# Routing 20 token blocks during attention, expert weights in dead buffers, and cell weights read with the adjacency

### What does this kernel compute?

```python
h = _layernorm(x)
edge_output = _gru_cell(node_adj_norm @ h, h, edge_Wih, ...)
node_output = _gru_cell(mean of the 3 _gat_head's, h, node_Wih, ...)
x = x + de[:, None] * edge_output + dn[:, None] * node_output
x1 = _layernorm(x)
x2 = x1 + causal_attention(_rmsnorm(x1, ln1_w)) @ wo.T
flat = _rmsnorm(x2, ln2_w)
probs = softmax(flat @ router_w.T)
tp, ti = top_k(probs, 2)                    # normed to a sum of 1
for e in range(8):
    hh = _silu(flat @ w1[e].T) * (flat @ w3[e].T)
    out = out + weights[:, e:e + 1] * (hh @ w2[e].T)
x = x + x2 + out
```

### What does the change do?

The shares become 20 and 6 blocks. For the first share, scaling, transposes, logits, choice (`choose`) and places (`place`) become tasks of attention's steps, from the start of chunk 5 on, and GpSimd scatters it within attention; `route` is cut into these two generators, whose operations stay the same. The second share is routed between the tiles of the expert loop. Gathers of the first share are added from tile 53 on (before: tile 49), and the sum of the two residual inputs moves into the loop. The expert weights are read in attention, into buffers that are no longer used there. The cells' weights are read at the start of the adjacency product, and the cells release their slots one step earlier. The diff, cut:

```diff
-SHARES = [(0, 16), (16, NB - 16)]
+SHARES = [(0, 20), (20, NB - 20)]
+EARLY = 5
 SPAN = [TOPK * nb + NE - 1 for _, nb in SHARES]
 TILES = sum(SPAN)
 BATCHES = [(n, min(4, end - n), k) for k, end in enumerate((SPAN[0], TILES)) for n in range(end - SPAN[k], end, 4)]
+EXTRA = {0: ("turn", EARLY), 1: ("turn", EARLY + 1), 2: ("logits", 1), 6: ("rank", 1)}
+BANK0 = [x for g in range(len(BATCHES)) for x in ([("take", 0)] if g == 0 else []) +
+         ([("take", g + 1)] if g + 1 < len(BATCHES) else []) + ([EXTRA[g]] if g in EXTRA else [])]
 ...
+            for g, kind in enumerate(("edge", "node")):
+                for dst, name in ((T["wi"], "_WihT"), (T["wh"], "_WhhT"), (T["bi"], "_bih"), (T["bh"], "_bhh")):
+                    sp.dma_start(dst[:, g, :], t[kind + name]).then_inc(T["s_gw"], 16)
 ...
             sp.dma_start(X, t["x"].rearrange("(b p) c -> p b c", p=P)).then_inc(s_in, 16)
-            for g, kind in enumerate(("edge", "node")):
-                sp.dma_start(wi[:, g, :], t[kind + "_WihT"]).then_inc(s_in, 16)
-                sp.dma_start(wh[:, g, :], t[kind + "_WhhT"]).then_inc(s_in, 16)
-                sp.dma_start(bi[:, g, :], t[kind + "_bih"]).then_inc(s_in, 16)
-                sp.dma_start(bh[:, g, :], t[kind + "_bhh"]).then_inc(s_in, 16)
-            sp.wait_ge(s_in, 16 * NIN)
+            sp.wait_ge(s_in, 16)
 
         @block.tensor
         def _(pe):
-            pe.wait_ge(s_in, 16 * NIN)
+            pe.wait_ge(s_gw, 16 * 8)
 ...
+                    v.wait_ge(s_pre, 2 * m + 2)
+                    v.sem_inc(s_slot, 1)
                     v.wait_ge(s_cand, m + 1)
-                    v.sem_inc(s_slot, 1)
 ...
-        sq = r = tile("sq", [P, NB, C])
+        sq = r = T["R"]
 ...
+    for c in range(EARLY):
+        tasks[first[EARLY] + 3 + c][2].append(("turn", c))
+    tasks[first[EARLY] + 9][0].append(("logits", 0))
+    tasks[first[EARLY] + 17][0].append(("rank", 0))
 ...
+            for dst, name in ((E["ln"], "ln2"), (E["rw"], "routerT"), (E["tie"], "tie"), (E["plan"], "plan")):
+                sp.dma_start(dst[:], t[name]).then_inc(E["s_in"], 16)
             sp.wait_ge(s_in, 16)
+            for g in range(len(GROUPS) - 1):
+                sp.wait_ge(T["s_stack"][g], 16 * STACK_DMAS)
+            sp.dma_start(E["w1"], t["w1T"]).then_inc(E["s_w"], 16)
+            sp.dma_start(E["w3"], t["w3T"]).then_inc(E["s_w"], 16)
+            sp.wait_ge(s_mr, number["row", len(QCH) - 1] + 1)
+            for i, (r0, rows) in enumerate(HTILES):
+                sp.dma_start(E["w2"][0:rows, :, i, :], t["w2T"][r0:r0 + rows]).then_inc(E["s_w"], 16)
 ...
+            g.wait_ge(T["s_clear"], 16 * len(SHARES))
+            scatter(g, T, E, 0)
 ...
+                elif what[0] == "turn":
+                    b0, nb = QCH[what[1]]
+                    pe.wait_ge(E["s_r"], what[1] + 1)
+                    for i in range(nb):
+                        m = pe.transpose(bank[:, i * P:(i + 1) * P], T["R"][:, b0 + i, :], T["eye"][:])
+                elif what[0] == "logits":
+                    b0, nb = SHARES[0]
+                    pe.wait_ge(s_mr, number["turn", EARLY - 1] + 1)
+                    for i in range(nb):
+                        m = pe.matmul(bank[:, i * NE:(i + 1) * NE], T["HT"][:, (b0 + i) * P:(b0 + i + 1) * P],
+                                      E["rw"][:], start=True, stop=True)
+                elif what[0] == "rank":
+                    b0, nb = SHARES[0]
+                    chosen = E["selb"][:, b0:b0 + nb, :].rearrange("p b e -> p (b e)")
+                    pe.wait_ge(E["s_sel"], 1)
+                    for i, w in enumerate((T["tri"], T["oneb"])):
+                        m = pe.matmul(bank[:, i * nb * NE:(i + 1) * nb * NE], w[:], chosen, start=True, stop=True)
 ...
+                if n == first[EARLY] + 1:
+                    a.wait_ge(s_sq, EARLY)
+                    a.activation(E["ms"][:, 0:nb], T["squares"][:, 0:nb], ACT.Sqrt, bias=T["eps"][:, 1:2],
+                                 scale=1.0 / C).then_inc(E["s_rt"], 1)
+                if n == first[EARLY] + 10:
+                    a.wait_ge(E["s_ex"], 1)
+                    a.activation(E["pr"][:, 0:nb, :], E["pr"][:, 0:nb, :], ACT.Exp).then_inc(E["s_exd"], 1)
 ...
+            first_half, second = choose(v, step, E, 0), place(v, step, E, 0)
             for n, (c, kb, i) in enumerate(steps):
+                k = n - first[EARLY] - 2
+                if k == 0:
+                    nb = SHARES[0][1]
+                    v.wait_ge(E["s_rt"], 1)
+                    step(v.reciprocal(E["scale"][:, 0:nb], E["ms"][:, 0:nb]))
+                if 0 <= k < EARLY:
+                    b0, nb = QCH[k]
+                    v.tensor_tensor(T["R"][:, b0:b0 + nb, :], XL[:, b0:b0 + nb, :],
+                                    E["scale"][:, b0:b0 + nb].unsqueeze(2).to_broadcast([P, nb, C]),
+                                    ALU.mult).then_inc(E["s_r"], 1)
                 for g in range(3):
                     if g == 2 and c and n == first[c]:
                         divide(c - 1)
                     for what in tasks[n][g]:
                         task(what)
+                if n >= first[EARLY] + 17:
+                    next(second, None)
+                    next(second, None)
+                elif n >= first[EARLY] + 9:
+                    next(first_half, None)
 ...
+def scatter(g, T, E, k):
+    g.wait_ge(E["s_slot"], k + 1)
+    for b in range(b0, b0 + nb):
+        for i in range(2):
+            g.indirect_dma_start(T["xtable"][k], bass.IndirectOffsetOnAxis(E["slot"][:, i, b:b + 1], 0),
+                                 T["R"][:, b, :], None).then_inc(E[f"s_put{k}"], 16)
 ...
+            scatter(g, T, E, 1)
 ...
+            def second_share():
+
+                nb = SHARES[1][1]
+                j = order["logits", 1]
+                v.wait_ge(s_x, j + 1)
+                v.tensor_copy(E["lg"][:, 0:nb, :], ps[:, 0, 0:nb * NE].rearrange("p (b e) -> p b e", e=NE)
+                              ).then_inc(s_xe, 1)
+                v.wait_ge(s_xe, j + 1)
+                yield from choose(v, step, E, 1)
+                j = order["rank", 1]
+                v.wait_ge(s_x, j + 1)
+                v.tensor_copy(E["rk"][:, :, 0:nb, :], ps[:, 0, 0:2 * nb * NE].rearrange(
+                    "p (k b e) -> p k b e", k=2, e=NE)).then_inc(s_xe, 1)
+                v.wait_ge(s_xe, j + 1)
+                yield from place(v, step, E, 1)
+                for b0, nb in QCH:
+                    step(v.tensor_tensor(X[:, b0:b0 + nb, :], X[:, b0:b0 + nb, :], XL[:, b0:b0 + nb, :], ALU.add))
+                    yield
 ...
+                if begin[2] <= n < begin[2] + 7 or begin[6] <= n:
+                    next(routing, None)
+                b = n - SPAN[0] - 6
 ...
+            pe.wait_ge(E["s_slot"], 1)
+            bank0(("take", 0))
 ...
+                if n < TILES:
+                    g = BATCH[n]
+                    at = n - BATCHES[g][0]
+                    if at == 0 and g + 1 < NB4:
+                        bank0(("take", g + 1))
+                    if at == 2 and g in EXTRA:
+                        bank0(EXTRA[g])
 ...
+            E["w1"], E["w3"] = (flat(x)[:, 0:NE * HID].rearrange("p (e h) -> p e h", e=NE) for x in T["parts"])
+            E["w2"] = flat(T["KA"])[:, 0:NE * len(HTILES) * C].rearrange("p (e i c) -> p e i c", e=NE, c=C)
```

More of the change, by code:

```diff
@@ L1181, in _ @@
             chunk_loop(v, cells)
+            v.wait_ge(s_in, 16)
             for b in range(NB):
@@ L1544, in task @@
                     v.tensor_copy(NR[:, c % 2, 0:width[c]], bank[:, 0:width[c]]).then_inc(s_mr, 1)
+                elif what[0] == "turn":
+                    c = what[1]
+                    v.tensor_scalar(T["HT"][:, c * BANK:c * BANK + width[c]], bank[:, 0:width[c]], E["ln"][:, 0:1], None,
+                                    ALU.mult).then_inc(s_mr, 1)
+                elif what[0] == "logits":
+                    nb = SHARES[0][1]
+                    v.tensor_copy(E["lg"][:, 0:nb, :], bank[:, 0:nb * NE].rearrange("p (b e) -> p b e", e=NE)
+                                  ).then_inc(s_mr, 1)
+                    v.wait_ge(s_mr, j + 1)
+                elif what[0] == "rank":
+                    nb = SHARES[0][1]
+                    v.tensor_copy(E["rk"][:, :, 0:nb, :], bank[:, 0:2 * nb * NE].rearrange(
+                        "p (k b e) -> p k b e", k=2, e=NE)).then_inc(s_mr, 1)
+                    v.wait_ge(s_mr, j + 1)
                 else:
@@ L1575, in _, with expert_state, choose @@
             v.wait_ge(s_sq, len(QCH))
-def route(v, step, T, k, ps, E):
+def expert_state(ctx, nc, T):
+    sem = lambda name: ctx.enter_context(nc.semaphore("x_" + name))
+    tile = lambda name, shape, dt=F32: ctx.enter_context(nc.sbuf_tensor("x_" + name, shape, dt))
+    most = SHARES[0][1]
+    E = {}
+    for name in ("pr", "sel", "md", "wt"):
+        E[name] = tile(name, [P, NB, NE])
+    E["selb"] = tile("selb", [P, NB, NE], BF16)
```

(244 more changed lines are left out.)

46 lines of the change are left out of this document (22 added, 24 removed).

### What did one profiled run look like?

One profiled execution on the slowest core, in us unless ns is written; L12 is line 12 of the kernel. 1 busy time (PEld: TensorE's weight loads), 2 busy tenths in 40 slices (PEclk: granted clock), 3 DMA queues, 4 the chain that ended last, 5 costly groups with the idle time before them and its releaser, 6 DMA issues. The chain is left out here.

```text
span 1750.2 us, 19547 instructions
## 1 busy us (share of the span) xinstructions
PE 1463.8 (84%) x7830; PEld 698.1 (40%) x7830; DVE 1069.4 (61%) x1428; ACT 652.0 (37%) x582; POOL 102.3 (6%) x109
## 2 busy tenths in 40 slices
PE   3898978699999999995947578989999988059991
PEld 3443348244444444442424122222222235047770
DVE  4555543688888888880766776676765312724462
ACT  3000000577676777671523112323343444013330
POOL 0000000000000000000000000000000000560154
PEclk9899988799999999997978699999999998579995
DMA  3476720322223232202023300000000002122222
GB/s 132 170 250 191 242 79 9 153 100 95 105 90 111 85 116 80 78 1 60 0 75 126 82 1 1 1 1 1 1 1 1 1 1 94 35 84 60 64 79 80
DMA packets 55981, 128.45 MB, mean 73 GB/s; under 512 B 6757, under 2 KB 40333, under 8 KB 52173
## 3 DMA queue, kind: packets, MB, share of 16 engines
q1 hardware_dynamic: 52557, 120.31, 20.8%
q0 software_dynamic: 3328, 6.82, 1.4%
HBM read 109.51 MB, written 13.76 MB: 70 GB/s over the span
## 5 line engine op out<-in xcount | busy, mean ns | idle before, releaser
L633 PE MATMUL m_G<-room,m_hw 128*128 128x512 f32 (+1 forms) x1092 | 442.1, 564 | 6.3 <-DVE room L575 6.3
L1539 DVE TENSOR_REDUCE t_pm<-t_M 128x1 f32<-128x512 f32 (+3 forms) x392 | 233.4, 631 | 139.6 <-PE t_M L1422 96.1
L633 PEld LDWEIGHTS m_G<-room,m_hw 128*128 128x128 f32 x1092 | 208.3, 191 | 242.0 <-issue 225.5
L1507 ACT ACTIVATE t_pt<-t_S 128x2048 f32<-128x2048 f32 (+1 forms) x110 | 168.5, 1532 | 318.6 <-PE t_S L1453 188.6
L300 PE MATMUL a_ps<-a_at,H 128*128 128x512 f32 (+1 forms) x364 | 164.3, 594 | 10.9 <-DVE a_mm L250 10.9
L1422 PE MATMUL t_M<-KA,QA 96*128 96x512 bf16 (+3 forms) x392 | 133.3, 381 | 39.1 <-DVE t_pm L1539 23.5
L575 DVE TENSOR_TENSOR room<-room 128x3328 f32<-128x3328 f32 x42 | 150.8, 3619 | 8.2 <-ACT room L603 5.5
L569 DVE TENSOR_SCALAR room<-NM,Ecol 128x3328 f32<-128x3328 f32 x52 | 101.6, 1953 | 65.5 <-PE m_G L633 63.7
L1422 PEld LDWEIGHTS t_M<-KA,QA 96*128 96x128 bf16 x392 | 34.9, 98 | 208.2 <-DVE t_pm L1539 168.7
L1447 PE MATMUL t_S<-Q,K 32*128 32x512 f32 (+3 forms) x880 | 108.7, 564 | 3.2 <-ACT t_pt L1507 0.6
L1469 PE MATMUL t_O<-t_pt,V 128*32 128x512 f32 (+3 forms) x880 | 102.6, 539 | 6.0 <-DVE t_os L1562 5.9
(11 more groups left out here) (264 smaller groups left out, 1657.1 us busy)
## 6 DMA issues: line engine op xcount, KB each, us to landing
a_at<-in_adjT SPq DMA_DIRECT2D x26, 896.0 KB, 4.6
room<-in_adjT SPq DMA_DIRECT2D x14, 1664.0 KB, 6.9
a_at<-in_adjT SPq DMA_DIRECT2D x26, 768.0 KB, 4.3
XR<-in_adjT SPq DMA_DIRECT2D x6, 1664.0 KB, 7.0
H<-in_adjT SPq DMA_DIRECT2D x6, 1664.0 KB, 6.8
e_xt<-xtable SPq DMA_DIRECT2D x15, 256.0 KB, 3.1
ytable<-e_y SPq DMA_DIRECT2D x15, 256.0 KB, 2.4
q_cs<-in_rope SPq DMA_DIRECT2D x1, 3328.0 KB, 11.2
```

Source lines behind the costliest of these rows:

```text
L633: m = pe.matmul(G[:, k, 0:w], hw[:, b % 2, h * C:(h + 1) * C], ys[n % NY][:, c0:c0 + w], start=(n == 0), stop=(n == HEADS * NB - 1), skip_ ...
L1507: a.activation(pt[:, n % 2, :, col:w], S[:, :, col:w], ACT.Exp, scale=float(HD) ** -0.5).then_inc(s_e, 1)
L1539: v.tensor_reduce(pm[:, kc, h, s:s + 1], bank[:, 0:w], AX, ALU.max).then_inc(s_mr, 1)
```

### How long did it take before?

| what | before |
|---|---|
| median of 3 runs (lowest to highest) | 1748.87 us (1748.08 to 1749.73) |
| profiled execution, its own time | 1752.13 us |
| span of the profile | 1750.2 us |
| mean granted clock of TensorE | 0.912 of full |
| TensorE busy | 1463.8 us, 84% |
| VectorE busy | 1069.4 us, 61% |
| ScalarE busy | 652.0 us, 37% |
| GpSimd busy | 102.3 us, 6% |
| DMA share from 20 to 40 us, and from 40 to 60 us | 0.00, 0.03 |

### Faster or slower?

The kernel now needs 2.8% less time.

| what | before | after |
|---|---|---|
| median | 1748.47 us (4 runs) | 1698.43 us (4 runs, 1698.03 to 1699.79) |
| ratio to before | | 0.9715, 95% interval 0.9704 to 0.9726 |
| profiled execution, its own time | 1752.13 us | 1698.44 us |
| span of the profile | 1750.2 us | 1696.6 us |
| mean granted clock of TensorE | 0.912 | 0.923 |

The account below looks back on a forecast made before the run. After attention the kernel was held bound by a chain of single waits, not an engine; 1749 - 75 - 13 + 16 + 7 - 5 = 1679 us, predicted as 1680 us, between 1664 and 1698.

Parts of the forecast that it names:

- the chain ahead of the experts: Between attention and first expert product: 79.5 us of single waits shrink to about 5 us, removing 75 us.
- what attention gets in return: In attention's fifth and sixth chunks: 12 us of added TensorE transposes and logits products, some 4 us waiting on VectorE.
- The cells' wait for their weights: At the recurrent cells' start: of 19.5 us waiting for weights, 13 us go, as the weights come early.
- Routing within attention: In attention's fifth and sixth chunks: 20 transposes, 20 logits products and waiting on VectorE add 16 us.
- The second share's routing within the expert loop: In the expert loop: about 7 us added for the second share's six blocks and two table loads.
- The tail: At the kernel's end: gathers after the last store, 23.9 us before, shrink by some 5 us.

### Why was the prediction too low?

The main cause of the gain, as forecast, is the chain ahead of the experts. The kernel before routed and scattered only after attention: from attention's last product of sums to the first expert product it took 84.6 us, and with the change it takes 10.3 us. The prediction put this term at 75 us; it is 74.3 us. About half of the old chain was GpSimd's 32 scatters and their landing (43.4 us, from 1503.03 to 1546.38). With the 40 scatters of the new first share put back behind attention, and the routing left inside it, the first load waited 57.16 us instead of 4.33 us and the kernel took 1756.39 us, 8 us more than before the change: the gain needs the scatters inside attention too. The early read of the expert weights is not what shortened this stretch. Before, the burst of transfers in which they came was over by 1490 us, some 60 us ahead of the first expert product. No run tried that read by itself.

Why the time is 1698.4 us and not the 1680 us of the prediction: the step that failed is what attention gets in return. The prediction charged it with 12 us of products and 4 us of waiting within the chunks, and put its start at nothing, without a reason. But the change also moves the router's four small reads there, behind 36 copies of queries and keys that SyncE needs 22.7 us to issue, and makes TensorE wait for them ahead of its first product. That product waited 36.4 us instead of 11.8 us: 24.6 us that the prediction lacked. With the four reads put ahead of the copies the kernel took 1676.07 us, 22.4 us less; with late reads and their wait alone added to the kernel before, that took 1778.32 us, 29.8 us more. Both sides price the wait, and without it the time lies within the forecast's range of 1664 to 1698 us. This could have been read beforehand: the wait for the four reads is a line of the change, and the wait of 11.8 us for the output weights, ahead of the copies, was in the trace before.

The page "DMA: Bandwidth & Descriptors" of the Trainium skill, in "Rules for kernel authors", advises to issue a transfer early, compute, and wait on its semaphore late. The change does this with the cells' weights and breaks it with the router's four reads. The trace agrees: the cells' wait went from 19.5 to 6.9 us, and attention's first wait grew by 24.6 us. The cure that was run is the earlier issue; no run moved the wait itself to the first use.

The other steps, one by one:

- The cells' wait for their weights, forecast to shrink by 13 us: it shrank by 12.6 us (19.5 to 6.9). Another 2.8 us came from the stages ahead of the cells. They go with the early reads, as the heads' first product into `m_G` started at 344.0 to 345.5 us in the four kernels that read the weights early and at 347.1 and 347.2 us in the two that do not; the cause was not traced. With the early read alone in the kernel before, the timed gain was 9.6 us.
- Between the cells' first product and the projections' first, 2.8 us were added that nothing had been forecast for. 1.7 us of them are a longer wait of TensorE for VectorE at the start of the projections, 25.2 us instead of 23.5 us; with the early read of the cells' weights alone it is not longer (23.4 us), and its cause is not known.
- Routing within attention, forecast at 16 us: 12.4 us from attention's first product to its last product of sums, and 12.8 us with the reads ahead of the copies. The products were cheaper than assumed: the 20 transposes kept TensorE busy for 3.1 us and the 20 logits products for 5.3 us, together 8.4 us, where 12 us were forecast.
- The second share's routing within the expert loop, forecast at 7 us: 7.3 us. No row stood behind the 7 us, so that they were met is luck. About half of the 7.3 us shows as a longer wait of TensorE for VectorE's `e_hT`, 5.2 us instead of 1.5 us.
- The tail, forecast to shrink by 5 us: it shrank by 11.0 us, from 37.3 to 26.3 us. As forecast, GpSimd's 52 gathers ended the kernel without a gap, 64 us from the start of the first (1625.5 us) to that of the last (1689.5 us), and 44.8 us of them lay within the expert loop, where 43 us had been estimated. The term was worked out too small: from the last expert product to the last gather it took 19.2 instead of 27.6 us, and from the last gather to the end 7.1 instead of 9.7 us, a part that the forecast had left out.

Without the 24.6 us of the opening wait the two traces would differ by 78.2 us, where the forecast's terms add up to 70 us. 3.7 us of these 8.2 us are the traced execution of the kernel before, which was slower than its median; the rest is what the smaller misses come to.

### What carries over to other kernels?

When work is moved into an earlier stage, follow its inputs too: where in the issuing engine's queue they stand, and at which instruction the consumer first waits for them. A wait put at the head of a stage, for data of which the first is used 350 us later, cost 24.6 us, a third of what the move had won. A chain of small steps between two stages that fill TensorE can be won back almost whole when it runs beside the earlier stage: here 74 us, for 12 us of added time in that stage. The whole chain has to move: with one link of it, the scatters, left behind, nothing of the gain remained.

### What did the runs show of the hardware that was not expected?

After a wait of 36.3 us TensorE's granted clock stayed at 0.50, the level of 1.2 GHz, from 1000 to 1040 us. In that time the engine was busy 4.87, 7.21, 8.80 and 9.04 us of each 10 us, its first product starting at 1004.0 us. That was with late reads added to the kernel before. In the changed kernel, after a wait as long (36.39 us), the clock was 0.50 to 1020 us, 28 us past the first product, and 1.00 between 1030 and 1040 us; the engine was busy 7.52 and 9.08 us of 10 from 1000 to 1020 us. In the kernel before, after a wait of 11.8 us, it was 1.00 from 1010 to 1030 us. What made it rise later in the one than in the other stays open.
